# Layer and group norms with their sums of squares in four 32-partition column tiles, and matmuls that spread the inverses back

### What is the reference?

```python
def _ln(x, w, b):                       # L1, L2: twice a layer; L3: three times, same form
    m = jnp.mean(x, axis=-1, keepdims=True)
    v = jnp.mean((x - m) ** 2, axis=-1, keepdims=True)      # over 512 channels: one value per token
    return (x - m) * jax.lax.rsqrt(v + EPS) * w + b
...
# L1, L2: after the scan over tokens, y is [B, L, 32 heads, 16]
gm = jnp.mean(y, axis=-1, keepdims=True)
gv = jnp.mean((y - gm) ** 2, axis=-1, keepdims=True)        # one value per token and head
y = ((y - gm) * jax.lax.rsqrt(gv + EPS)).reshape(B, L, C) * gn_w + gn_b
x = x + y * g @ Wo.T
```

### What was edited?

The sum of squares no longer stands on all 128 partitions. Each of the four sequences' 112 columns (L = 112, HB = 4) gets a matmul of its own with 32 columns of weights, written to partitions 32s to 32s+31, so that the statistics of all 448 tokens stand in a 128x112 tile. Root and reciprocal work on this tile. Then four matmuls of 112 columns with new constant matrices (`widen`, 128x4x128, loaded at the start) spread the inverses back to 128x448 in a PSUM bank, and VectorE multiplies from there. For the group norm the multiplication moves from GpSimd to VectorE, and `mean16` shrinks to 128x32. The group norm's next tile now waits for this multiplication and not for the root. The assumed durations in the scheduler are changed with it. In the late layers the norm's plan has a fourth piece, `norm_c`.

```diff
-        var = work("PE", 3.1, "r_var", tag, after=sq, bank=True)
-        std = work("ACT", 0.7, "r_std", tag, of=var)
-        inv = work("DVE", 2.95, "r_inv", tag, after=[std])
-        normed = chain([work("DVE", 0.55, "r_normed", tag, ct, after=[inv]) for ct in range(CT)])
+        var = work("PE", 0.8, "r_var", tag, after=sq, bank=True)
+        std = work("ACT", 0.35, "r_std", tag, of=var)
+        inv = work("DVE", 0.85, "r_inv", tag, after=[std])
+        wide = work("PE", 0.8, "r_wide", tag, after=[inv], bank=True)
+        normed = chain([work("DVE", 0.62, "r_normed", tag, ct, of=wide) for ct in range(CT)])
...
-                dev = work("PE", 0.8, "r_dev", n, ct, after=[centred])
-                std = work("ACT", 0.7, "r_stdy", n, ct, after=[dev])
-                before.append(std)
-                inv = work("DVE", 2.9, "r_invy", n, ct, after=[std])
-                gated = work("POOL", 1.1, "r_gated", n, ct, after=[inv])
+                dev = work("PE", 0.3, "r_dev", n, ct, after=[centred])
+                std = work("ACT", 0.35, "r_stdy", n, ct, after=[dev])
+                inv = work("DVE", 0.85, "r_invy", n, ct, after=[std])
+                wide = work("PE", 0.8, "r_widey", n, ct, after=[inv])
+                gated = work("DVE", 0.62, "r_gated", n, ct, after=[wide])
+                before.append(gated)
...
-    def norm_3(tag):
-        return [("norm_a", tag), ("norm_m", tag), ("norm_b", tag)]
+    def late_norm(tag):
+        return [("norm_a", tag), ("norm_m", tag), ("norm_b", tag), ("norm_c", tag)]
...
-        std = sb(ctx, "std", [P, HN])
+        std = sb(ctx, "std", [P, L])
+        widen = sb(ctx, "widen", [P, HB, P])
...
+        def part(s):
+            return slice(32 * s, 32 * s + 32)
...
             def variance(tag, cts):      # TensorE, late layers
...
-                    e.matmul(ps[:, 4, 0:HN], ones[:, :], sq[ct], start=ct == 0, stop=ct == CT - 1).then_inc(*VAR.mark(tag, ct))
+                    for s in range(HB):
+                        m = e.matmul(ps[part(s), 4, 0:L], ones[:, 0:32], sq[ct][:, s * L:(s + 1) * L], start=ct == 0, stop=ct == CT - 1)
+                    m.then_inc(*VAR.mark(tag, ct))
...
+            def spread_inverse(tag, bank):
+                q.wait_ge(*INV.at(tag))
+                claim(bank, (NORMED, (tag, CT - 1)))
+                for s in range(HB):
+                    m = e.matmul(ps[:, bank, s * L:(s + 1) * L], widen[:, s, :], std[:, :], start=True, stop=True)
+                m.then_inc(*WIDE.mark(tag))
+
+            def norm_c(tag):
+                spread_inverse(tag, 4)
...
             def r_var(tag, bank):
...
-                    m = e.matmul(norm_stat(tag, bank), ones[:, :], norm_place(tag)[2][ct], start=ct == 0, stop=ct == CT - 1)
+                    for s in range(HB):
+                        m = e.matmul(ps[part(s), bank, 0:L], ones[:, 0:32], sq[ct][:, s * L:(s + 1) * L], start=ct == 0, stop=ct == CT - 1)
...
             def r_dev(n, ct):
...
-                e.matmul(ps[:, 5, 0:HN], mean16[:, :], ks[HALVES[n][1]][:, ct, :], start=True, stop=True).then_inc(*DEV.mark(n, ct))
+                for s in range(HB):
+                    m = e.matmul(ps[part(s), 5, 0:L], mean16[:, :], ks[HALVES[n][1]][:, ct, s * L:(s + 1) * L], start=True, stop=True)
+                m.then_inc(*DEV.mark(n, ct))
+
+            def r_widey(n, ct):
+                q.wait_ge(*INVY.at(n, ct))
+                claim(5, (GATED, (n, ct)))
+                for s in range(HB):
+                    m = e.matmul(ps[:, 5, s * L:(s + 1) * L], widen[:, s, :], ks[HALVES[n][1]][:, ct, 0:L], start=True, stop=True)
+                m.then_inc(*WIDEY.mark(n, ct))
...
-                    q.wait_ge(*NORMED.at(NORMS[NORMS.index(tag) - 1], CT - 1))
-                e.activation(std[:, :], ps[:, bank, 0:HN], ACT.Sqrt, bias=col("M_eps")).then_inc(*STD.mark(tag))
+                    q.wait_ge(*WIDE.at(NORMS[NORMS.index(tag) - 1]))
+                e.activation(std[:, :], ps[:, bank, 0:L], ACT.Sqrt, bias=col("M_eps")).then_inc(*STD.mark(tag))
...
-                e.activation(ks[HALVES[n][1]][:, ct, :], ps[:, 5, 0:HN], ACT.Sqrt, bias=col("M_eps")).then_inc(*STDY.mark(n, ct))
+                e.activation(ks[HALVES[n][1]][:, ct, 0:L], ps[:, 5, 0:L], ACT.Sqrt, bias=col("M_eps")).then_inc(*STDY.mark(n, ct))
...
             def norm_b(tag):             # VectorE, late layers
-                _, cen, _ = norm_place(tag)
                 inverse(tag)
-                q.wait_ge(*INV.at(tag))
+
+            def norm_c(tag):
                 for ct in range(CT):
-                    e.tensor_tensor(cen[ct], cen[ct], std[:, :], ALU.mult).then_inc(*NORMED.mark(tag, ct))
+                    r_normed(tag, ct, 4)
...
-            def r_normed(tag, ct):
+            def r_normed(tag, ct, bank):
                 cen = norm_place(tag)[1][ct]
-                q.wait_ge(*INV.at(tag))
-                e.tensor_tensor(cen, cen, std[:, :] if tag == FIRST_L3 else seq(std[:, :]), ALU.mult).then_inc(*NORMED.mark(tag, ct))
+                q.wait_ge(*WIDE.at(tag))
+                e.tensor_tensor(cen, cen, norm_stat(tag, bank), ALU.mult).then_inc(*NORMED.mark(tag, ct))
...
             def r_invy(n, ct):
-                s = ks[HALVES[n][1]][:, ct, :]
+                s = ks[HALVES[n][1]][:, ct, 0:L]
                 q.wait_ge(*STDY.at(n, ct))
                 e.reciprocal(s, s).then_inc(*INVY.mark(n, ct))
+
+            def r_gated(n, ct):          # VectorE; the same multiplication on GpSimd is gone
+                y = vs[HALVES[n][1]][:, ct, :]
+                q.wait_ge(*WIDEY.at(n, ct))
+                e.tensor_tensor(y, y, ps[:, 5, 0:HN], ALU.mult).then_inc(*GATED.mark(n, ct))
...
+                e.dma_start(widen[:, :, :], consts[:, 4 * P:8 * P].rearrange("p (s m) -> p s m", s=HB)).then_inc(*EARLY.mark("widen"))
```

More of the change, by code:

```diff
@@ L587, in make_plan @@
                 linear(("X", *group, "o"))
-                norm = items(first[2:], norm_3(("X", hf, 1)))
+                norm = items(first[2:], late_norm(("X", hf, 1)))
                 items(values(after, 1), norm)
@@ L592, in make_plan @@
             linear(("X", *group, "o"))
-            for piece in norm_3(("M", hf)):
+            for piece in late_norm(("M", hf)):
                 do(*piece)
@@ L596, in make_plan @@
             if after:
-                norm = items(values(after, 0), norm_3(("X", hf + 1, 0)))
+                norm = items(values(after, 0), late_norm(("X", hf + 1, 0)))
                 norm = items(keys(after, 0, None), norm)
@@ L645, in build @@
         CENTRE, DEV = event("centre_product"), event("deviation_product")
+        WIDE, WIDEY = event("inverse_spread"), event("y_inverse_spread")
         TILE = event("key_value_product")
@@ L670, in build @@
         OWN, OWNV, KV, SCANNED, Y, INVY = event("own"), event("own_value"), event("key_value"), event("scanned"), event("y"), event("y_inverse")
+        GATED = event("y_scaled")
         FFN, KK = event("ffn_input"), event("kk_scaled")
@@ L678, in build @@
         RECV = event("received")
-        GATED, GATE = event("y_scaled"), event("y_gated")
+        GATE = event("y_gated")
         x = sb(ctx, "x", [P, CT, NH, HN])
@@ L708, in build @@
             block16 = sb(early, "block16", [P, P])
-            mean16 = sb(early, "mean16", [P, P])
+            mean16 = sb(early, "mean16", [P, 32])
             centre16 = sb(early, "centre16", [P, P])
@@ L783, in norm_place @@
                 return ([seq(x[:, ct, hf, :]) for ct in range(CT)], [xa_now[:, ct] for ct in range(CT)],
-                        [seq(rs[hf][:, ct, :]) for ct in range(CT)])
+                        [rs[hf][:, ct, :] for ct in range(CT)])
             if tag == FIRST_L3:
@@ L1041, in r_var @@
             def r_var(tag, bank):
+                sq = norm_place(tag)[2]
                 claim(bank, (STD, (tag,)))
@@ L1044, in r_var, with r_wide @@
                     q.wait_ge(*SQ.at(tag, ct))
-                    m = e.matmul(norm_stat(tag, bank), ones[:, :], norm_place(tag)[2][ct], start=ct == 0, stop=ct == CT - 1)
+                    for s in range(HB):
+                        m = e.matmul(ps[part(s), bank, 0:L], ones[:, 0:32], sq[ct][:, s * L:(s + 1) * L], start=ct == 0, stop=ct == CT - 1)
                 m.then_inc(*VAR.mark(tag, CT - 1))
+            def r_wide(tag, bank):
+                spread_inverse(tag, bank)
             def r_hidden(layer, hf, i, bank):
@@ L1190, in barrier @@
                 barrier_waits(q, place)
-            does = {f.__name__: f for f in (linear, linear_by_input, score0, turn0, weigh0, norm_a, norm_m, norm_b, r_product, r_mean, r_var,
-                                            r_hidden, r_mix, r_dec_in, r_dec, r_own, r_spread, r_gather, r_centre, r_dev, value, key,
+            does = {f.__name__: f for f in (linear, linear_by_input, score0, turn0, weigh0, norm_a, norm_m, norm_b, norm_c, r_product, r_mean,
```

(23 more changed lines are left out.)

### Where does the old version spend its time?

The page is one execution under the profiler, slowest core; times in us unless marked ns, Lnnn a source line. Parts: engine busy times, 40 slices in busy tenths (PEclk is TensorE's granted clock), DMA queues, the critical chain, the costliest instruction groups (busy, mean ns, idle before and its releaser), DMA issues.

```text
span 3348.1 us, 35646 instructions
## 1 busy us (share of the span) xinstructions
PE 2987.4 (89%) x13688; PEld 2251.3 (67%) x13688; DVE 1850.1 (55%) x3472; ACT 1224.2 (37%) x2709; POOL 728.1 (22%) x324
## 2 busy tenths in 40 slices
PE   7877897898888789999989999798999998999979
PEld 4532333344333378888878888686888887888868
DVE  0123978939799254654555555454465455555454
ACT  1111232232232244443444444344444444444333
POOL 0011644524554101112102111021111210211101
PEclk9987888899898899999999999898999999999989
DMA  4311011011012101101101011131010100101111
GB/s 164 150 42 38 13 49 38 26 38 63 13 51 75 50 13 38 39 26 51 39 13 51 26 39 38 43 108 49 31 38 35 47 30 26 51 26 38 39 38 62
DMA packets 29480, 154.33 MB, mean 46 GB/s; under 512 B 5168, under 2 KB 10416, under 8 KB 13824
## 3 DMA queue, kind: packets, MB, share of 16 engines
q1 hardware_dynamic: 29312, 152.05, 13.1%
HBM read 150.07 MB, written 1.84 MB: 45 GB/s over the span
## 4 chain that ended last, share of the span: by engine, by line
PE 68%; DVE 18%; ACT 8%; issue 3%; DMA 2%; POOL 1%; SPq 0%; ACTq 0%; DVEq 0%; POOLq 0%
PE ps L950 12%; PE ps L1031 10%; PE ps L1129 4%; PE ps L1131 4%; PE ps L1130 4%; PE ps L1146 4%; PE ps L1148 4%; PE ps L1147 4%; PE ps L1183 3%; PE ps L963 3%; DVE buf L1709 3%; ACT w_hi L1225 3%; DVE scratch L1791 2%; PE ps L1066 2%; PE ps L1170 2%
## 5 line engine op out<-in xcount | busy, mean ns | idle before, releaser
L865 POOL TENSOR_TENSOR w_lo<-raw,w_hi 128x2048 fp32r<-128x2048 f32 (+1 forms) x80 | 331.8, 4147 | 1897.4 <-ACT w_hi L1225 1897.4
L1146 PE MATMUL ps<-ctx_hi,w_hi 128*128 128x376 f32 x1024 | 351.3, 343 | 8.2 <-DVE k_lo L1778 4.9
L1147 PE MATMUL ps<-ctx_lo,w_hi 128*128 128x376 f32 x1024 | 346.5, 338 | 0.0
L1148 PE MATMUL ps<-ctx_hi,w_lo 128*128 128x376 f32 x1024 | 346.3, 338 | 0.0
L1837 POOL TENSOR_TENSOR buf<-buf,r 128x896 f32<-128x896 f32 x128 | 277.4, 2170 | 288.4 <-DVE buf L1709 238.4
L1129 PE MATMUL ps<-w_hi,ctx_hi 128*128 128x512 f32 (+1 forms) x768 | 310.7, 405 | 7.8 <-DVE ctx_lo L865 4.9
L1130 PE MATMUL ps<-w_lo,ctx_hi 128*128 128x512 f32 (+1 forms) x768 | 304.4, 396 | 0.0
L1131 PE MATMUL ps<-w_hi,ctx_lo 128*128 128x512 f32 (+1 forms) x768 | 304.0, 396 | 0.0
L1494 ACT ACTIVATE scratch<-ps,soft 112x376 f32<-112x376 f32 x256 | 147.1, 574 | 406.6 <-DVE soft L1787 406.6
L1709 DVE TENSOR_TENSOR_SCAN buf<-w,ps 128x448 f32<-128x448 f32 x256 | 269.6, 1072 | 16.7 <-ACT w L1402 9.6
L1183 PE MATMUL ps<-pt,v_hi 128*128 128x224 f32 (+1 forms) x768 | 221.4, 323 | 60.0 <-DVE pt L865 60.0
(11 more groups left out here) (224 smaller groups left out, 6248.1 us busy)
## 6 DMA issues: line engine op xcount, KB each, us to landing
raw<-weights SPq DMA_DIRECT2D x80, 1024.0 KB, 4.9
plain<-weights SPq DMA_DIRECT2D x40, 1024.0 KB, 4.9
r<-ctxT SPq DMA_DIRECT2D x5, 752.0 KB, 5.1
r<-ctx_tok SPq DMA_DIRECT2D x4, 768.0 KB, 7.4
row_raw<-ctxT SPq DMA_DIRECT2D x16, 188.0 KB, 2.5
k<-ctxT SPq DMA_DIRECT2D x3, 752.0 KB, 10.4
w<-ctxT SPq DMA_DIRECT2D x3, 752.0 KB, 13.2
x<-xT SPq DMA_DIRECT2D x2, 896.0 KB, 12.3
```

The costliest lines, as they stand in the source:

```text
L865: return e.tensor_tensor(dst, src, hi.bitcast(F32), ALU.subtract)
L1146: e.matmul(ps[:, bank, 0:SP], hi, ctx_pair[0][:, bb, ct, :], start=ct == 0, stop=False)
L1147: e.matmul(ps[:, bank, 0:SP], hi, ctx_pair[1][:, bb, ct, :], start=False, stop=False)
L1148: m = e.matmul(ps[:, bank, 0:SP], lo, ctx_pair[0][:, bb, ct, :], start=False, stop=ct == CT - 1)
```

### How long did it take before?

| | before |
|---|---|
| median of 3 runs | 3349.93 us (3347.93 to 3350.99) |
| profiled execution, its own time | 3349.99 us |
| its span in the profile | 3348.1 us |
| PE, PEld busy | 2987.4 us (89%), 2251.3 us (67%) |
| DVE, ACT, POOL busy | 1850.1 (55%), 1224.2 (37%), 728.1 us (22%) |
| chain that ended last | PE 68%, DVE 18%, ACT 8%, issue 3%, DMA 2%, POOL 1% |

### Faster or slower?

The edit saved 0.9% of the run time.

| | before | after |
|---|---|---|
| median | 3350.46 us (3347.93 to 3352.18) | 3319.03 us (3317.11 to 3322.02) |
| ratio after / before | | 0.991, 95% interval 0.9898 to 0.9922 |
| span in the profile | 3348.1 us | 3315.3 us |

A forecast was written before the change was run, and what follows sets the result against it. The prediction took the recurrent layers as bound by waits alternating between nearly full TensorE and VectorE. Layer norms 18, group norm 7 less 5, late layers 4 gave 24 us; 5 us off for waits left 3331 us, 3306 to 3351 in 8 of 10.

The forecast's parts named there:

- The reciprocals stand on the path, in both kinds of norm: Recurrent layers: six layer-norm and five of sixteen group-norm reciprocals in the chain of waits, 2.95 us each, to become 0.85.
- The sum of squares, 3.0 us to an estimated 1.5, and the spreading, 1.2 more: Layer norm on TensorE: 32 short instructions take 1.5 us, eight spreading ones 1.2; 2.5 us less per norm in all.
- Seven recurrent layer norms give 18 us, the group norm 2: Recurrent layers: seven layer norms at 2.5 us save 18; group norm saves 7 on the path, TensorE takes 5 back.
- The price of the group norm on TensorE: Group norm: the sum falls from 1.1 to perhaps 0.5 us, spreading adds 1.2, so 0.6 more for each of sixteen.
- VectorE's gain of 1.5 us: Group norm: VectorE saves 2.1 us and gains a multiplication of 0.6, so 1.5 us less.
- the five of sixteen reciprocals: Group norm in the recurrent layers: only five of sixteen counted as on the path, together 7 us less.
- The late layers give 4 us: Late layers: four norms, two of them open ahead of the MLP, give about 4 us less in all.
- 5 us for waits of TensorE, since the order assumes 0.8 us for a spreading: Orders of issue built on a too short spreading make TensorE wait now and then, a loss of 5 us.
- The strongest way to slower, TensorE standing 2 us at each of the sixteen group-norm spreads: TensorE waits for VectorE, busy with scans: 32 us lost against 24 gained, about 3358 us; chance of slower 0.14.

### Why the prediction had the direction right and several of its terms wrong

The forecast was 3331 us; the changed kernel took 3319.03, where the kernel before took 3350.46. The main cause of the gain is the cheaper norm arithmetic, in the layer norms as in the group norm: root and reciprocal now run on a quarter of the columns, and the sum of squares in four column tiles. With the splits of the late layers' first weights (into a high and a low part, by ScalarE and GpSimd) moved apart in the order of issue, the kernel with the norms of before took 3345.99 us, with only the layer norms changed 3323.05, with only the group norm changed 3333.87, and with both 3301.37, so the change is worth 44.6 us there, give or take a few. Which of sum, root, reciprocal and (in the group norm) the multiplication that went from GpSimd to VectorE gives how much was not run apart. In the kernel as it was changed 17.7 of the 44.6 are lost: three splits, each waiting for the load of the next one's weights into a shared buffer, stand in ScalarE's queue ahead of the last recurrent norm's squares. They stood there before as well, but began 24.5 us ahead of that norm's mean; now the norm comes 37.1 us earlier, the splits begin 2.2 us ahead of its mean, and TensorE waits 22.3 us. Moving only the splits brought the changed kernel from 3319.03 to 3301.37 us.

- **The reciprocals stand on the path, in both kinds of norm: right.** They took 2.95 us and were to take an estimated 0.85; measured 0.845. VectorE's share of the chain fell from 18% to 15% of the span.
- **The sum of squares, 3.0 us to an estimated 1.5, and the spreading, 1.2 more: both sized too dear where TensorE's granted clock is full.** In the chain of the changed kernel, at a granted clock of 1.00 (2.4 GHz):

```profile
1066.16 0.91 PE ps L1069 x32
...
1070.27 0.89 PE ps L1039 x8
```

  The 32 recorded instructions of the sum take 0.91 us, and the eight of the spreading 0.89. By its pieces such a norm goes from 3.02 + 0.64 + 2.95 = 6.6 us (sum, root, reciprocal) to 0.91 + 0.36 + 0.86 + 0.89 = 3.0, some 3.5 less and not 2.5. Where TensorE has stood idle ahead of it, in the last recurrent norm, the granted clock is 0.50 (1.2 GHz) and the same two take 2.04 and 2.06. The sum passes as many columns as before (32 x 112 = 8 x 448) in 0.91 us instead of 3.0, 3.3 times faster, so the four 32-column tiles run beside each other. The Trainium skill, TensorEngine Tiling (Array Packing), Theoretical Speedup, states up to four times where the small dimension is at most 32; the trace agrees, with 3.3 of 4.
- **Seven recurrent layer norms give 18 us, the group norm 2: not so.** With only the layer norms changed the recurrent layers up to the last norm were 9 us shorter, with only the group norm 11, with both 29. The price of the group norm on TensorE was right (0.64 us a tile measured, 0.6 forecast), as was VectorE's gain of 1.5 us. The step that failed is adding up what stood on the chain of waits. For the layer norms it gave too much: each is cheaper by more than forecast where the clock is full, yet TensorE's idle time up to the last norm fell only from 146.5 to 140.0 us with them alone. For the group norm, counting only the five of sixteen reciprocals that the chain showed gave too little: with it alone TensorE's idle time fell to 129.9 us, and with both changed to 117.6. A shorter piece off the chain can also bring forward the scans over tokens behind it on VectorE, which works in order; TensorE's wait for these scans fell from 61.5 to 48.2 us with both changed, but only to 56.8 with the group norm alone. So that this is the reason for 11 instead of 2 is argued and not shown, and why both together give 9 us more than their sum stays open; changed durations in the scheduler alone moved the kernel by 8 us one way and 27 the other here, so the excess may come from the order of issue.
- **The late layers give 4 us: they gave 14.6.** This step failed by its size, since it counted four norms where there are five, and only the two ahead of the MLP as open. Those two gave about what was forecast: the one of the second half took 11.6 us from its first sum to the MLP's first matmul (3253.41 to 3264.96), now 9.3 (3222.57 to 3231.91). But the norm at the start of the second half, which runs among the keys and values, was open as well. TensorE's wait there before (engine, line, waited for: us, times, longest):

```profile
PE ps L1146 <- DVE k_lo L1778: 4.9, 1, 4.9
```

  and after:

```profile
PE ps L1165 <- DVE k_lo L1821: 0.9, 1, 0.9
```

  The reciprocal of 2.95 us stood in VectorE's queue, ahead of the evictions (k_lo) that free TensorE's banks (before):

```profile
2279.51 2.95 DVE L1607 RECIPROCAL std<-std 128x448 f32<-128x448 f32 x1 [1.26 <-ACT std L1300]
2282.50 2.23 DVE L1614 TENSOR_TENSOR scratch<-scratch,std 128x448 f32<-128x448 f32 x4
...
2288.89 1.63 DVE L1778 SCALAR_TENSOR_TENSOR k_lo<-ps,vec,k_hi 128x375 fp32r<-128x375 f32 x3
```

  The idle time also cost clock: before, the granted clock is 1.00 from 2284 to 2287 us, TensorE stands 4.95 us, and from 2290 to 2293 it is 0.50, with 0.31 us from one matmul's start to the next where it was 0.17. Over the stretch with this norm it is 0.83 before (2266 to 2296 us) and 0.93 after (2241 to 2266). By the starts of the same matmuls in the two traces the lead grows from 24.5 us ahead of this norm (2266.03 and 2241.52) to 31.9 behind it (2297.13 and 2265.27), 7.4 us at this norm alone. Not all of it need be the reciprocal: the norm's plan has one piece more, and so one of these evictions now goes ahead of the norm's multiplications (at 2254.32, right behind the reciprocal). The two were not run apart.
- **5 us for waits of TensorE, since the order assumes 0.8 us for a spreading: a loss of this size was there, but not at the spreads.** With the durations of both spreads and of the sum set to 1.3, and the splits apart, the kernel took 8.1 us less (3301.37 to 3293.24; by the ratios to the kernel before 11). TensorE's idle time ahead of the spreads didn't fall by it (layer norms 9.0 us, then 10.5; group norm 0.4, then 0.5). Its wait for VectorE's scans did, from 48.2 to 37.6 us.
- **The strongest way to slower, TensorE standing 2 us at each of the sixteen group-norm spreads: it did not come.** TensorE sat idle 0.4 us in all ahead of them.
- **Missed altogether: the splits, whose chain the earlier norm laid open.** The forecast had a list scheduler with changed durations in view, but looked for its harm only at the spreads. It came at a piece that the change doesn't touch, and that had been covered by TensorE's other work. That the kernel ended within the range (3306 to 3351 us) is in part luck, by two errors of opposite sign: 44.6 us gained instead of 24, and 17.7 lost instead of 5. That makes 26.9; moving the splits apart is worth 1.6 us to the kernel before, and the other 2.9 of the 31.4 are the difference between its medians in the two sets of runs (3350.46 and 3347.61).

### What carries over to other kernels?

Statistics that stand alike on all partitions are work done over and over, here four times: put them in column tiles, do root and reciprocal there, and spread the inverse by a small matmul, first of all where the slow instruction stands in the queue of the engine that evicts. Where a program makes the order of issue from assumed durations, compare landmarks of the two traces (starts of instructions that both have) from stage to stage, and look ahead of every long wait for a piece whose real length (here a split of 11 us with its load, assumed at 2) the scheduler doesn't know. Such a piece can cost nothing until what covered it gets faster, as here, where a norm came 37 us forward and then waited 22.3 us for splits that had never held it up. A wait in the trace is an upper bound of what its removal gives: 14.0 us were waited for a gate, and 1.6 came back.

### What did the runs show of the hardware?

A VectorE multiplication with one operand in PSUM isn't held up by GpSimd here, one with both operands in SBUF is. The norm's multiplication before (both in SBUF; min, median and max ns), and after (one in PSUM):

```profile
L1637 DVE TENSOR_TENSOR xa<-xa,std x32: 593/618/1529, 191.5 to 1127.8; 128x448 f32<-128x448 f32 x32
```

```profile
L1675 DVE TENSOR_TENSOR xa<-xa,ps x32: 589/611/621, 186.8 to 1110.2; 128x448 f32<-128x448 f32 x32
```

The median is nearly the same, but the mean fell from 801 to 608 ns, 6.2 us over the 32, a gain that the forecast didn't have. The subtraction behind it in the same norms (`sx`), which still has both operands in SBUF, went from a mean of 658 to one of 720 ns, which takes 2.0 us of it back. Of the 36 before (four more in tmp_a), 15 overlap a tensor operation of GpSimd in time, with a mean of 1010 ns; of the 56 after, 16 do, with a mean of 604. With the splits moved apart the same is seen at full length, in the changed kernel:

```profile
1091.28 0.62 DVE L1692 TENSOR_TENSOR sx<-xa 128x448 f32<-128x448 f32 x1
...
1092.19 4.79 POOL L882 TENSOR_TENSOR w_lo<-raw,w_hi 128x2048 fp32r<-128x2048 f32 x1 [8.27 <-ACT w_hi L1273]
1092.54 4.92 DVE L1692 TENSOR_TENSOR sx<-xa 128x448 f32<-128x448 f32 x1
```

An operation of 0.62 us takes 4.92 and ends with GpSimd's: some 4.3 us on the chain that both kernels with splits apart still pay (4.92 us with the norms of before too), and about what the kernel before lost again behind the last norm when its splits were moved. The Trainium skill, SBUF — State Buffer, section "SBUF: two separate sides", states that a VectorE operation with two SBUF inputs and a GpSimd operation that reads SBUF exclude each other on a shared pair of ports for the whole instruction; the trace agrees, with 4.92 us against 0.62, for the one that began 0.35 us behind GpSimd's.

A reciprocal of 448 columns took 2950 ns and one of 112 columns 845. An estimate from these two sizes is (2950 - 845)/(448 - 112) = 6.3 ns for a column and 0.14 us of a fixed part; a quarter of the columns takes 29% of the time.
